# Layers 1 to 3 replanned for eight tiles in flight, with the normalisation applied by VectorE

## The diff under test

`steps2` gets other assumed times, and its step `norm` becomes two: `rstd` on GpSimd and `apply` on VectorE. `plan2` picks among the steps of earliest start by the tile's number as long as tiles wait to enter, and then by the longest remaining chain. `FLOW2` goes from 6 to 8; the buffers of the last set lie over tensors that are used up by the preparations of this stretch, and GpSimd waits for these before it fills the constants in them. Sets 4 to 7 use semaphores of layer 0 that exist already.

```diff
-FLOW2 = 6
+FLOW2 = 8
...
-        stats = add(f"stats{k}", DV, 0.66, last)
-        norm = add(f"norm{k}", PO, 1.5, stats)
+        stats = add(f"stats{k}", DV, 0.68, last)
+        norm = add(f"rstd{k}", PO, 1.0, stats)
+        norm = add(f"apply{k}", DV, 0.42, norm)
...
-            add("store", PO, 0.1, norm)
-            y = add("gate", PE, 0.15, turned, takes=True)
-            add("logits", DV, 0.16, y, empties="gate")
+            add("store", PO, 0.65, norm)
+            y = add("gate", PE, 0.4, turned, takes=True)
+            add("logits", DV, 0.17, y, empties="gate")
...
-            scores = add(f"s{l}", PE, 0.96, q, takes=True)
+            scores = add(f"s{l}", PE, 0.74, q, takes=True)
...
-            av = add(f"av{l}", PE, 2.25, *turned, takes=True)
+            av = add(f"av{l}", PE, 2.1, *turned, takes=True)
...
-                best = min(best or (9e9,), (start, tl, -rest[i], i, time, units[0][1] if units else None))
-        start, tl, _, i, time, unit = best
+                key = start, (tl if waiting else -rest[i])
+                if best is None or key < best[0]:
+                    best = key, start, tl, i, time, units[0][1] if units else None
+        _, start, tl, i, time, unit = best
...
         for s in range(STREAMS, FLOW2):
+            if s == FLOW2 - 1:
+                offset[0] = phase_start
             stats.append(keep(f"stats{s}", [P, 6]))
...
             for s in range(STREAMS, FLOW2):
+                if s == FLOW2 - 1:
+                    pool.wait_ge(rhs_sb, 1)
+                    pool.wait_ge(k_built, 1)
                 nc.gpsimd.memset(low_T[s][:], 1.0).then_inc(spare_ready, 1)
                 nc.gpsimd.memset(probs[s][:, HJ:], 0.0).then_inc(spare_ready, 1)
-            pool.wait_ge(rhs_sb, 1)
-
-            def norm2(k):
+
+            def rstd2(k):
                 def step(tl):
                     s = LANE2[tl]
                     pool.wait_ge(*signal2(aggr2[s], nth(tl, 6, k)))
-                    if k == 1 and TURN2[tl]:
-                        pool.wait_ge(*signal2(kept2[s], 16 * TURN2[tl]))
                     link(nc.gpsimd.tensor_scalar(rstd[s][:, 1:2], mean_var[s][:, 1:2], EPS, None, ALU.add))
-                    link(nc.gpsimd.tensor_tensor(rstd[s][:, 0:1], rstd[s][:, 1:2], minus_half[:], ALU.pow))
-                    nc.gpsimd.tensor_scalar(xn[s][:], x_all[:, tl, :], mean_var[s][:, 0:1], rstd[s][:, 0:1],
-                                            ALU.subtract, ALU.mult).then_inc(xn2[s].sem, 1)
+                    nc.gpsimd.tensor_tensor(rstd[s][:, 0:1], rstd[s][:, 1:2], minus_half[:], ALU.pow)\
+                        .then_inc(rstd2_done[s].sem, 1)
                 return step
...
+            def apply2(k):
+                def step(tl):
+                    s = LANE2[tl]
+                    dve.wait_ge(*signal2(rstd2_done[s], nth(tl, 6, k)))
+                    if k == 1 and TURN2[tl]:
+                        dve.wait_ge(*signal2(kept2[s], 16 * TURN2[tl]))
+                    nc.vector.tensor_scalar(xn[s][:], x_all[:, tl, :], mean_var[s][:, 0:1], rstd[s][:, 0:1],
+                                            ALU.subtract, ALU.mult).then_inc(xn2[s].sem, 1)
+                return step
```

## The program it belongs to

```python
def _layernorm(x, axis=-1, eps=1e-05):
    m = jnp.mean(x, axis=axis, keepdims=True)
    v = jnp.var(x, axis=axis, keepdims=True)
    return (x - m) / jnp.sqrt(v + eps)
...
x = x + _L0_xattn_ref(_layernorm(x), ctx_1024, ...)          # 16 heads of 64
x = x + _L0_ffn_ref(_layernorm(x), ...)                      # 32 experts, top 1
x = x + _L1_xattn_ref(_layernorm(x), ctx_1024, ctx_1024, ...) # 16 heads of 16, causal
x = x + _L1_ffn_ref(_layernorm(x), ...)                      # gelu((h U1) V1 + b1) U2 V2 + b2
x = x + _L2_xattn_ref(_layernorm(x), ctx_1024, ctx_1024, ...)
x = x + _L2_ffn_ref(_layernorm(x), L2_ffn_rhs)               # int8-quantised matmul
x = x + _L3_xattn_ref(_layernorm(x), ctx_1024, ctx_1024, mask, ...)
x = x + _L3_ffn_ref(_layernorm(x), ...)                      # 8 experts, top 2
```

## Baseline

| | us |
| --- | --- |
| time, median of 3 runs | 1798.33 (1796.04 to 1808.05) |
| time of the profiled execution | 1794.45 |
| its span in the trace | 1792.8 |
| the stretch of layers 1 to 3 in it | 742 to 1283 |
| TensorE busy in the whole span | 1544.7 |
| VectorE busy | 715.5 |
| GpSimd busy | 626.5 |
| ScalarE busy | 544.2 |

### Its profile

The page is one execution under the profiler, slowest core; times in us unless marked ns, Lnnn a source line. Parts: engine busy times, 40 slices in busy tenths (PEclk is TensorE's granted clock), DMA queues, the critical chain, the costliest instruction groups (busy, mean ns, idle before and its releaser), DMA issues.

```text
span 1792.8 us, 29445 instructions
## 1 busy us (share of the span) xinstructions
PE 1544.7 (86%) x11159; PEld 1400.9 (78%) x11160; DVE 715.5 (40%) x1436; ACT 544.2 (30%) x995; POOL 626.5 (35%) x995
## 2 busy tenths in 40 slices
PE   7789878982999999599879899988469999999994
PEld 6577757871999999488778888867359999999993
DVE  2457335733111112556655766655421111111113
ACT  3213122210222221254455455543112222222220
POOL 2011101016444442633543544353134444444440
PEclk9799988995999999699887999997579999999997
DMA  9210011026877653100000000000032402142004
GB/s 333 81 47 4 11 52 47 1 83 234 306 259 258 224 191 99 36 1 1 7 7 4 5 7 7 1 7 7 6 153 93 153 29 70 45 162 94 21 18 146
DMA packets 84690, 148.35 MB, mean 83 GB/s; under 512 B 32250, under 2 KB 67519, under 8 KB 77570
## 3 DMA queue, kind: packets, MB, share of 16 engines
q0 software_dynamic: 32256, 98.11, 15.7%
q1 hardware_dynamic: 52354, 49.15, 8.4%
HBM read 237.19 MB, written 32.15 MB: 150 GB/s over the span
## 4 chain that ended last, share of the span: by engine, by line
PE 69%; DVE 12%; POOL 7%; DMA 5%; issue 4%; ACT 3%; DVEq 0%; SPq 0%; POOLq 0%; ACTq 0%
PE banks L2044 16%; PE banks L1757 13%; PE banks L2053 7%; PE banks L1765 6%; PE banks L1924 5%; POOL xn L835 3%; PE banks L1748 3%; PE banks L1910 2%; PE banks L1884 2%; PE banks L1942 2%; PE banks L1866 1%; PE banks L1897 1%; POOL rstd L834 1%; DVE mx L1192 1%; PE banks L1973 1%
## 5 line engine op out<-in xcount | busy, mean ns | idle before, releaser
L2044 PE MATMUL banks<-x_inT,w_in 128*128 128x128 f32 x2560 | 292.2, 277 | 0.4 <-DMA w_in<-w_in,load_now 0.2
L2044 PEld LDWEIGHTS banks<-x_inT,w_in 128*128 128x128 f32 x2560 | 288.9, 193 | 1.6 <-issue 0.5
L1757 PE MATMUL banks<-xnT,w_in 128*128 128x128 f32 x1536 | 175.2, 277 | 0.0
L1757 PEld LDWEIGHTS banks<-xnT,w_in 128*128 128x128 f32 x1536 | 173.5, 193 | 0.4
L1569 DVE TENSOR_TENSOR hid<-banks,act 128x512 f32<-128x512 f32 x80 | 55.4, 692 | 280.7 <-ACT act L1124 280.7
L897 ACT ACTIVATE xnT<-banks 128x256 f32<-128x256 f32 x208 | 74.5, 384 | 232.5 <-PE banks L1648 128.3
L2053 PE MATMUL banks<-w_out,hid 128*128 128x256 f32 x640 | 141.5, 379 | 0.0
L897 ACT ACTIVATE probsT<-banks 128x512 f32<-128x512 f32 (+4 forms) x210 | 99.3, 503 | 109.8 <-PE banks L1910 52.5
L2053 PEld LDWEIGHTS banks<-w_out,hid 128*128 128x128 f32 x640 | 120.2, 190 | 15.4
L1924 PE MATMUL banks<-v_bd,probsT 128*128 128x51 f32 x960 | 127.8, 294 | 4.4 <-ACT probsT L897 4.2
L1924 PEld LDWEIGHTS banks<-v_bd,probsT 128*128 128x128 f32 x960 | 125.3, 212 | 7.8 <-issue 4.1
(11 more groups left out here) (265 smaller groups left out, 2647.1 us busy)
## 6 DMA issues: line engine op xcount, KB each, us to landing
sorted_dram<-zeros SPq DMA_DIRECT2D x6, 1024.0 KB, 10.2
xn<-sorted_dram SPq DMA_DIRECT2D x48, 128.0 KB, 4.5
y_dram<-qT SPq DMA_DIRECT2D x48, 128.0 KB, 1.7
xn_dram<-xn POOLq DMA_DIRECT2D x32, 128.0 KB, 2.0
rows<-y_dram SPq DMA_DIRECT2D x8, 512.0 KB, 6.9
rel_dram<-rel_q SPq DMA_DIRECT2D x2, 1632.0 KB, 6.2
band_dram<-rel_q SPq DMA_DIRECT2D x2, 1264.0 KB, 4.4
x_all<-x SPq DMA_DIRECT2D x2, 1024.0 KB, 9.5
```

The source lines that it names most:

```text
L1757: last = mm(ps[s][:, a, f * P:f * P + P], w[:, kc, f * P:f * P + P], xnT[s][:, kc, :], start=kc == 0, stop=kc == KC - 1)
L2044: last = mm(ps[2 * s + 1 - n][:, a, f * BLK:(f + 1) * BLK], w_in3[s][:, a, kc, at:at + P], x_inT[s][:, kc, :], start=kc == 0, stop=kc == K ...
```

## Timing with the edit

Run time went down by 3.2%.

| | before | after |
| --- | --- | --- |
| median, us | 1797.72 (1796.04 to 1808.05, 4 runs) | 1742.5 (1737.65 to 1746.41, 4 runs) |
| ratio, 95% interval | | 0.968 (0.9636 to 0.9724) |
| span of the profiled execution, us | 1792.8 | 1741.2 |
| layers 1 to 3, us | 742 to 1283 | 742 to 1233 |

The kernel became faster by 3.2%. The traced spans differ by 51.6 us, and 50 us of them lie between 742 and 1283.

The account below looks back on a forecast made before the run. TensorE was taken as the fullest engine from 742 to 1283 us (busy 475.33 of 541), though not a pure limit. Savings of 15, 20 and 15 us, together 50, gave 1748 us, range 1712 to 1785.

Parts of the forecast that it names:

- the first term of the sum: Layers 1 to 3: 15 of the 23 us of TensorE's waits for the normalised tile beyond the fill are saved.
- The second term: Layers 1 to 3: 20 us from clock regained, as the pace in stretches at 0.83 rises when gaps go.
- The third term: End of layers 1 to 3: 15 of the 43 us of draining are saved.
- The other way round: Layers 1 to 3: VectorE waits for GpSimd's late deviation, softmaxes slip; stage grows 15 us, to 1813 us; no own chance.

## Review

### Why the prediction was right in size and wrong in one step

Forecast were 1748 us, within 1712 to 1785, with 0.84 on faster by over 1%. Measured were 1742.5 us. The stretch was to shrink by 50 us and did: it ends at 1233 us in place of 1283, with the same 3776 matmuls in it.

The main cause of the measured outcome is the new fixed order of steps, and it has two parts of like size; the move to VectorE brought nothing alone and 1.05 points on top of the new order. The first part is the new rule. Put alone into the kernel before, it made it faster by 1.05% (ratio 0.9895, 0.9844 to 0.9946). With the rule alone taken out of the changed kernel, 1.6 of the 3.2 points of gain were left and 1.6 were lost (0.9841 against 0.968). In both cases the count of matmuls at 1100 us did not move (2636 with and without it in the old kernel; 2932 without and 2930 with it in the changed one). All of the difference came after that: the rest took 167 us in place of 183, and 133 in place of 157. With the lowest tile always first, the last tiles are left to run alone: the last 43 us before held 120 matmuls at clock 0.56, and after the change 315 at 0.92.

The second part is eight tiles in flight and the new assumed times, taken together. Added to a kernel with only the move to VectorE, they took it from ratio 1.0007 to 0.9841; added to the kernel with only the new rule (and with the true 2.3 us for the layer norm's GpSimd step), from 0.9895 to 0.9785. Their gain is made early: at 1100 us the first of these pairs had done 2759 and 2932 matmuls, the second 2636 and 2781.

The step that failed is the first term of the sum, 15 us from the wait for the normalised tile being shortened by the move to VectorE. The wait did shrink by just that, from 23.2 to 8.0 us beyond the fill. But with the move alone in the kernel before, it shrank as well (to 8.5 us) and the time stayed where it was: 1797.1 us, ratio 1.0007 (0.9984 to 1.0029). Three other waits of TensorE, for the softmax and for the quantised tile, rose from 16.7 to 30.1 us, and its idle time in all went from 65.7 to 71.8 us. VectorE had 96 operations more in its fixed order; that these pushed the others back is likely, but not shown. The step was also sized by a like operation of 354 ns, and the real one took 444 ns. That kernel was 123 matmuls ahead at 1100 us and lost them again by the end. The prediction read a wait as time that can be had; with the wait shortened, others took its place.

What the move is worth shows only with a plan that can keep the lead. With the application on GpSimd again and a plan made for that (2.3 us for the step), and all else as changed, the kernel took 1755.92 us, ratio 0.9785 (0.9742 to 0.9828). So the move, with the plan made for it, accounts for about 1.05 points in this company and for none in the old one, and two thirds of the gain need no move at all.

The prediction also counted on eight tiles in flight and on times nearer to the measured ones to fill gaps, without a term of their own. With six tiles in the changed kernel, the time was 1743.34 us (0.9714, 0.9672 to 0.9755), and with the old times 1747.52 us (0.9739, 0.9692 to 0.9785): neither can be told from the changed kernel. Yet together they brought 1.7 points with the old rule and 1.1 with the new one, as told above. So the sum left a large share at nothing. Whether one of them would do in place of the other stays open, since they were never both taken out of the changed kernel.

The second term, 20 us of regained clock, was right in kind and too small: TensorE's busy time for the same matmuls fell by 30 us, at a granted clock of 0.92 in place of 0.88. In TensorE's timelines the same 20 matmuls of the value product take 4.47 us at 1250 us in the kernel before, at a granted clock of 0.50 from 1249.9 to 1254.4, that is at the lower level of 1.2 GHz, and 2.35 us at 1216 us in the changed kernel, at 1.00 from 1215.6 to 1218.1, that is at 2.4 GHz. Before the slow ones, TensorE had idled in pieces, 1.52 and 2.95 us among them. The Trainium skill, "TensorE: Matmul & The Clock Gate", section "HAM oscillation — how this bites in real kernels", tells of a kernel with waits between its bursts of matmuls, in which the engine falls back to the half-rate clock at each wait and the next burst starts slow. This trace agrees in kind, with those 4.47 and 2.35 us.

The third term, 15 us from the drain, was about right for the new rule in the kernel before (16 us, 183 to 167) and too small in the changed one (24 us, 157 to 133). The kernel before needed 43 us for its last 120 matmuls; the changed one did its last 151 in the 23 us from 1210 to 1233. The rule also has a price for which no term stood: with eight tiles it brings seven tiles to the quantised part together, and TensorE ran 40 matmuls from 1138 to 1160 us, where with the old rule it ran 145. The terms overlap, since the clock is also part of the drain. That a first term which brings nothing by itself, a clock term that was too small and a gain without a term meet at 50 us is partly luck.

The other way round, VectorE standing still for GpSimd's deviation, was named at 15 us of loss. VectorE stood still 11.8 us in all for it, in 18 waits of at most 1.0 us, and was busy 351 of 491 us: but for the hole from 1138 to 1160 us, it had the room.

The Trainium skill, "GPSIMD Engine Reference", section "4.1 Engine selection", sends elementwise work to VectorE and calls GpSimd about half as fast for operations with two tensor inputs, but roughly at line rate with one. The direction agrees with this trace. The size doesn't: this operation has one tensor input and took 1271 ns on GpSimd against 444 ns on VectorE, 2.9 times as long. The measurement decides.

The rule has two halves, the lowest tile while tiles wait to enter and the longest remaining chain after that. Only the second one acts. `plan2` gives the same steps in the same order with either rule until the last tile has entered: the first 1074 of 1488 steps in the kernel before (16 tiles of 93 steps), the first 1024 of 1584 in the changed one.

What stays open: the move was not tried with the order of steps held fixed, so its 1.05 points hold the shorter operation and the other plan together. Eight tiles and the new times were not told apart.

### What to carry to other kernels

Where a program fixes the order of all steps ahead of time, the longest wait in the profile names a link, not a gain: ask what the engine would wait for next, and count finished work at a fixed moment (here matmuls at 1100 us) to see whether a lead is kept. Look at the drain early. Here a priority that always served the oldest tile left the last ones to run alone, at a low granted clock; a tie-break by the longest remaining chain gave more than any other single change (1.05 points alone, 1.6 in company), at the price of one hole where it brought tiles to the same engine together. Try a new plan before moving work: with the rule, eight tiles and a plan by the true cost (2.3 us in place of 1.5 for GpSimd's three operations), two thirds of the gain were there without the move. And test changes in pairs too: two that can each be taken out for nothing brought 1.1 to 1.7 points together.

### What the runs showed of the hardware that was not expected

One matmul group tells the clock: 20 matmuls of 128x51 in float32, the same in shape and number, in TensorE's timeline of the kernel before and then of the kernel after.

```profile
1246.75 2.39 PE L1910 MATMUL banks<-ident,probs 128*128 128x128 f32 x10 [2.95 <-ACT probs L1063]
...
1249.90 4.47 PE L1924 MATMUL banks<-v_bd,probsT 128*128 128x51 f32 x20
```

```profile
1215.69 2.35 PE L1946 MATMUL banks<-v_bd,probsT 128*128 128x51 f32 x20
```

The kernel with the application back on GpSimd had TensorE idle 44.4 us of 502 (502 less 457.56), less than the 45.8 us of the changed kernel, and was still slower by 11 us in this stretch. Its TensorE was busy 12.3 us longer for the same matmuls, at clock 0.90 in place of 0.92. So between two orders with nearly equal idle time the granted clock alone can make the whole difference. That it comes from how the idle time is spread is likely, but was not measured.
